# Filling matmuls at both ends of a pipelined graph network, and two attention normalisations moved from DVE to ACT

## The edit

Four things are changed together. (1) The attention vectors of the four heads are loaded as one row and spread over the partitions by four f32 matmuls with a vector of ones; the head weights come in four DMAs; DVE does the 16 dot products at the very start, ahead of the masks. (2) TensorE's HEAD and TAIL get pieces F: each F is two fp32r matmuls of 512 columns into a free bank, whose result nobody reads (42 in HEAD, 31 in TAIL). (3) The probabilities of the two single-head attentions (stages B and D) are normalised by two ACT activations with a scale each, in place of two DVE multiplications each. (4) All HEAD and TAIL strings are new; of ORDER only ACT's string changes, by one B and one D for the two new pieces.

```diff
 HEAD = {
-    "pe": "AAAAAAAAAAAAXAABABBBBABBBBAAXBABXAAAAAAAASBAACBBBCBABBCCAXBCACBBACBAAAACCAAACCAAC",
+    "pe": "SFFFFFFFFFAFAFFFFFFFFFFFFFFFFAAFFFAFFAAAAAAAAFABBABBAFFFBBBFAAFBBBAFXAAAAAABAAFBBBBAABCACCCBCCBAAFXABBCBACABACACCXAAAAFCXFA",
...
 ORDER = {
     "pe": "BABBDBCADBCDXCDBCBCACABCDBBDABDAACACACCAADAADCA",
     "dve": "DCBABADBBDXBADDDBBDCCCCAACCBCAABBBDDABABDADABDACAABADCCCDCDBDA",
-    "act": "XBADBBCABDCBAACCBDABAADCABBADADCDAABCCCDAACAAAAAACBD",
+    "act": "XBADBBCABDCBBAACCBDABAADCABBADADCDAABCCCDAADCAAAAAACBD",
...
 TAIL = {
-    "pe": "BBBBADBCADBDBDCCACACDBCBBDADBAACACACAADCCAACDBBBDCBDBCDDCBCBCCDBBBCDCCDABCCCDDCDCCDCDDCCCDDCCDCCDCDDDDDDDDDD",
+    "pe": "BABBDCBACBCDDDBCBACADCBDABBACAABAADACCAACCDCDFBBCDBCBDCDCBDCCBFDCDFBBBDFFFCCBCDCDFCFFFFCFFFDCCCDCCDDDDFCCCDFCCFFCDDFFDFDADDFFFFFDDFDFFFFDD",
...
-                sp.dma_start(raw_wh, io["w_heads"].rearrange("h (c p) n -> p h c n", p=P)).then_inc(raw_heads, 16)
-                yield
-                sp.dma_start(raw_a, io["a_heads"].rearrange("(a h) (k n) -> a h k n", a=1, k=2).broadcast_to([P, H0, 2, D])).then_inc(raw_att, 16)
+                sp.dma_start(row_a, io["a_heads"].rearrange("(a h) n -> a h n", a=1)).then_inc(raw_att, 16)
+                w_h = io["w_heads"].rearrange("h (c p) n -> p h c n", p=P)
+                for h in range(H0):
+                    sp.dma_start(raw_wh[:, h:h + 1], w_h[:, h:h + 1]).then_inc(raw_heads[h], 16)
+                    if h == 1:
+                        yield
...
+            def normalise(g, e, twice, den, ready, done):
+
+                act.wait_ge(ready, g + 1)
+                for t in range(T):
+                    last = sc_.activation(twice[:, t, :, :], bc(e[:, t:t + 1, :], [P, 2, NODES]), ACT.Copy, scale=den[:, 0, t:t + 1])
                 last.then_inc(done, 1)
...
                 exps(g, lg2, rmax2, rden2, row_max2_ready, exp2_ready)
                 yield
+                normalise(g, lg2, lg2d, rden2, row_sum2_ready, prob2_ready)
+                yield
...
                 exps(g, lg3, m3, d3, row_max3_ready, exp3_ready)
                 yield
+                normalise(g, lg3, lg3d, d3, row_sum3_ready, prob3_ready)
+                yield
...
+                ve.memset(ones[:, :], 1.0).then_inc(ones_set, 1)
+                dve.wait_ge(att_spread, H0)
+                for h in range(H0):
+                    dve.wait_ge(raw_heads[h], 16)
+                    dot_products(att_dots, [(raw_wh[:, h, c, :], raw_a[:, h, k, :], wa[:, c, k * H0 + h:k * H0 + h + 1])
+                                            for c in range(C) for k in range(2)], junk, 4 * h)
+                yield
                 dve.wait_ge(pool_set, 10)
...
                 dve.wait_ge(exp2_ready, g + 1)
-                ch.add(ve.reciprocal(rden2[:, 0, :], rden2[:, 0, :]))
-                yield
-                ch.wait()
-                for t in range(T):
-                    last = ve.tensor_scalar(lg2d[:, t, :, :], bc(lg2[:, t:t + 1, :], [P, 2, NODES]), rden2[:, 0, t:t + 1], None, ALU.mult)
-                    if t < T - 1:
-                        ch.add(last)
-                last.then_inc(prob2_ready, 1)
+                ve.reciprocal(rden2[:, 0, :], rden2[:, 0, :]).then_inc(row_sum2_ready, 1)
+                yield
                 yield
...
+                pe.wait_ge(ones_set, 1)
+                pe.wait_ge(raw_att, 16)
+                for h in range(H0):
+                    te.matmul(psum[:, 2 + h, :], ones[0:1, :], row_a[:, h, :], start=True, stop=True).then_inc(att_spread, 1)
                 yield from ()
+
+            def spare(tail, times):
+
+                if tail:
+                    RA.acquire(pe, groups, 0)
+                else:
+                    pe.wait_ge(pool_set, 10)
+                bank = RA.bank(0) if tail else RD.bank(0)
+                for n in range(times):
+                    if n:
+                        yield
+                    for k in range(2):
+                        te.matmul(bank.rearrange("p (a n) -> p a n", a=4), ident[:, :],
+                                  bc(ident[:, :].rearrange("p (a n) -> p a n", a=1), [P, 4, P]), start=True, stop=True)
```

More of the change, by code:

```diff
@@ L37 @@
 HEAD = {
-    "pe": "AAAAAAAAAAAAXAABABBBBABBBBAAXBABXAAAAAAAASBAACBBBCBABBCCAXBCACBBACBAAAACCAAACCAAC",
[L39 to L42, removed]
+    "pe": "SFFFFFFFFFAFAFFFFFFFFFFFFFFFFAAFFFAFFAAAAAAAAFABBABBAFFFBBBFAAFBBBAFXAAAAAABAAFBBBBAABCACCCBCCBAAFXABBCBACABACACCXAAAAFCXFA",
+    "dve": "SSSAAASAASAAASAAAAAAABAABABBBABBSAAAAAAAABASABABABBBBABBCBBBABXASBACBCCAABCCCACBAXABBBABBACXAXBAABAABCCCAC",
+    "act": "ASAAAASAASASAAXAAAAAAAAXAASAXBBBBABBABAABAAAAABAABAAAAAAABBABBAXBCBABBCSCCAABAAAABCAAABBCCACBACCAAABAAACA",
+    "pool": "SAAAAAXAAABBABXBAAAABAAABCBCBAAAAAXCX",
+    "sp": "SSXSXSXSXXABXBAXCAX",
 }
@@ L53 @@
 TAIL = {
-    "pe": "BBBBADBCADBDBDCCACACDBCBBDADBAACACACAADCCAACDBBBDCBDBCDDCBCBCCDBBBCDCCDABCCCDDCDCCDCDDCCCDDCCDCCDCDDDDDDDDDD",
[L55 to L58, removed]
+    "pe": "BABBDCBACBCDDDBCBACADCBDABBACAABAADACCAACCDBCDFBBCDBCBDCDCBDCCBFDCDFBBBDFFFCCBCDCDFCFFFFCFFFDCCCDCCDDDDFCCCDFCCFFCDDFFDFDADDFFFFFDDFDFFFFDD",
+    "dve": "DCABBABDDBABDDBDBDCAACCCABACCACABBABADADABBDDCADBABCDCDCBDCDCDBBBDBDBDDDCDCBBCCCCCBDDDDBBBDCBBBDCBCBCDDCCDDDCCDDDCDCDCCACDCDDDCDCDCDCDDDDDDDDDDDDDDDDDD",
+    "act": "DBACBBABBCDBAACCBADDAABDDAACAABBAABADAACCDCDCACABACDBCDBBBBDCBCCDBDBDCDBBCADDCDCCCBBCCDCDCCDDCCDDDCCDCCDDCDDDDDDDDDDD",
+    "pool": "ABACBDBBCAAADABBACCBDCBDCCCDDCDD",
+    "sp": "CBDBCCDDAD",
 }
@@ L80, in series, with pipeline @@
         yield from stage
-def pipeline(eng, key, groups, setup, x, a, b, c, d):
+def pipeline(eng, key, groups, setup, x, a, b, c, d, spare=None):
     end = groups - 1
+    fill = [{"F": spare(n, order[key].count("F"))} if spare else {} for n, order in enumerate((HEAD, TAIL))]
     take(HEAD[key], S=setup(), X=series(x(0, True), x(1), x(2), x(3)), A=series(a(0, True), a(1), a(2)),
-         B=series(b(0, True), b(1)), C=c(0, True))
+         B=series(b(0, True), b(1)), C=c(0, True), **fill[0])
     with eng.Fori(4, groups) as g:
@@ L90, in pipeline @@
     take(TAIL[key], A=a(end), B=series(b(end - 1), b(end)), C=series(c(end - 2), c(end - 1), c(end)),
-         D=series(d(end - 3), d(end - 2), d(end - 1), d(end)))
+         D=series(d(end - 3), d(end - 2), d(end - 1), d(end)), **fill[1])
 class Banks:
@@ L289, in build_program @@
         eps = sb("eps", [P, 1], F32)
+        ones = sb("ones", [1, P], F32)
         xt1 = sb("xt1", [P, 2, C, G], F32R)
@@ L306, in build_program @@
         raw_wp = work[:, late:late + 2048].rearrange("p (k c n) -> p k c n", k=4, c=C)
-        raw_a = work[:, late + 2048:late + 4096].rearrange("p (h k n) -> p h k n", h=H0, k=2)
+        row_a = work[0:1, late + 2048:late + 4096].rearrange("p (h n) -> p h n", h=H0)
         raw_wf = work[:, late + 2048:late + 3072].rearrange("p (k c n) -> p k c n", k=2, c=C)
@@ L316, in build_program @@
         psum = ctx.enter_context(nc.psum_tensor("psum", [P, 8, 512], F32))
+        raw_a = psum[:, 2:2 + H0, :].rearrange("p h (k n) -> p h k n", k=2)
         def ring(name, i, uses):
@@ L322, in build_program @@
         RA, RB, RC, RD = ring("a", 0, 11), ring("b", 2, 8), ring("c", 4, 11), ring("d", 6, 9)
-        raw_heads, raw_att, raw_out, raw_att2 = sem("raw_heads"), sem("raw_att"), sem("raw_out"), sem("raw_att2")
+        raw_heads, raw_att = [sem(f"raw_heads_{h}") for h in range(H0)], sem("raw_att")
+        ones_set, att_spread = sem("ones_set"), sem("att_spread")
+        raw_out, raw_att2 = sem("raw_out"), sem("raw_att2")
         raw_ffn, raw_proj, raw_msg, raw_last = sem("raw_ffn"), sem("raw_proj"), sem("raw_msg"), sem("raw_last")
@@ L374, in build_program @@
         prob2_ready = sem("prob2_ready")
+        row_sum2_ready, row_sum3_ready = sem("row_sum2_ready"), sem("row_sum3_ready")
         hid_hi = sem("hid_hi")
@@ L593, in setup @@
             def setup():
-                act.wait_ge(raw_heads, 16)
+                for loaded in raw_heads:
+                    act.wait_ge(loaded, 16)
                 sc_.activation(wh[0][:, :, :, :], raw_wh, ACT.Copy).then_inc(heads_rounded, 1)
@@ L624, in exps @@
                     last = sc_.activation(e[:, t, :], e[:, t, :], ACT.Exp, bias=peak[:, 0, t:t + 1], accum_out=den[:, 0, t:t + 1])
+                last.then_inc(done, 1)
+            def normalise(g, e, twice, den, ready, done):
+                act.wait_ge(ready, g + 1)
+                for t in range(T):
+                    last = sc_.activation(twice[:, t, :, :], bc(e[:, t:t + 1, :], [P, 2, NODES]), ACT.Copy, scale=den[:, 0, t:t + 1])
                 last.then_inc(done, 1)
@@ L797, in _, with dot_products @@
             ch_s.start(0)
-            def dot_products(sem, pairs, slots):
+            def dot_products(sem, pairs, slots, done=0):
                 for n, (w, a, out) in enumerate(pairs):
@@ L803, in dot_products @@
                     if n % len(slots) == len(slots) - 1:
```

(12 more changed lines are left out.)

## The program it belongs to

```python
def _gat_heads(x, adj, W, a):                      # layer 0: 4 heads, then again with 1 head
    Wh = einsum('bnf,hfo->bhno', x, W)
    f1 = einsum('bhno,ho->bhn', Wh, a[:, :O]); f2 = einsum('bhno,ho->bhn', Wh, a[:, O:])
    e = f1[:, :, :, None] + f2[:, :, None, :]
    e = where(e > 0, e, 0.01 * e)
    e = where(adj[None, None] > 0, e, -1e9)
    return einsum('bhnm,bhmo->bhno', softmax(e, axis=-1), Wh)

def layer0(x):
    h = elu(_gat_heads(x, adj, W_heads, a_heads)).transpose(0, 2, 1, 3).reshape(B, N, -1)
    out = elu(_gat_heads(h, adj, W_out[None], a_out[None])[:, 0])
    return layernorm(relu(out @ w1 + b1) @ w2 + b2 + out) * gamma + beta

def layer3(X):
    h = einsum('bnf,fo->bno', X, W)
    e = leaky_relu(h @ a[0] + swapaxes(h @ a[1], 1, 2), 0.2) + -1e9 * (1 - adj)
    return concatenate([einsum('bij,bjo->bio', softmax(e, -1), h), h], -1)

x = layernorm(x + layer0(x))
x = layernorm(x + layer1(x))   # 8-head dot-product attention, masked by adj
x = layernorm(x + layer2(x))   # deg * (x @ Wi + b) + adj @ (x @ Wj)
x = layernorm(x + layer3(x))
```

## The kernel as it stood

| | |
|---|---|
| time, median of 3 runs | 1375.51 us (1375.4 to 1376.41) |
| profiled execution, its own time | 1374.87 us |
| span of the profiled execution | 1373.1 us |
| TensorE matmul busy | 1243.5 us, 91% |
| DVE busy | 1113.6 us, 81% |
| ACT busy | 884.6 us, 64% |
| POOL busy | 559.4 us, 41% |
| mean granted TensorE clock | 0.973 |

### Its profile

One profiled execution on the slowest core, in us unless ns is written; L12 is line 12 of the kernel. 1 busy time (PEld: TensorE's weight loads), 2 busy tenths in 40 slices (PEclk: granted clock), 3 DMA queues, 4 the chain that ended last, 5 costly groups with the idle time before them and its releaser, 6 DMA issues.

```text
span 1373.1 us, 39083 instructions
## 1 busy us (share of the span) xinstructions
PE 1243.5 (91%) x13632; PEld 1160.1 (84%) x13632; DVE 1113.6 (81%) x2780; ACT 884.6 (64%) x2695; POOL 559.4 (41%) x507
## 2 busy tenths in 40 slices
PE   1677999999999999999999999999999999999874
PEld 1566999998988999999889999989889999998863
DVE  4556788888888888889888888898888888897653
ACT  2435667666777676766776767667776766667431
POOL 3223444444444434444344444444444344443310
PEclk9979999999999999999999999999999999999965
DMA  6110111111111101010111110111111011100000
GB/s 197 54 32 20 37 36 33 32 40 35 34 42 42 42 27 42 31 42 27 42 42 42 31 38 31 42 31 38 42 42 42 27 36 36 42 27 21 21 13 15
DMA packets 58859, 53.01 MB, mean 39 GB/s; under 512 B 4592, under 2 KB 58416, under 8 KB 58704
## 3 DMA queue, kind: packets, MB, share of 16 engines
q1 hardware_dynamic: 58336, 51.92, 12.8%
q0 software_dynamic: 496, 0.73, 0.3%
HBM read 40.05 MB, written 8.39 MB: 35 GB/s over the span
## 4 chain that ended last, share of the span: by engine, by line
PE 72%; issue 11%; POOL 6%; DVE 5%; ACT 4%; DMA 1%; POOLq 0%; ACTq 0%; SPq 0%; DVEq 0%
PE psum L1128 18%; PE psum L1129 16%; PE psum L1130 16%; POOL hid_lo L553 3%; POOL att_lo L550 3%; PE psum L1285 2%; PE psum L1244 2%; PE psum L1364 2%; PE psum L1348 2%; PE psum L1155 2%; PE psum L1166 2%; PE psum L1335 1%; PE psum L1175 1%; ACT att_hi L708 1%; PE psum L1143 1%
## 5 line engine op out<-in xcount | busy, mean ns | idle before, releaser
L533 POOL TENSOR_TENSOR heads_lo<-work,heads_hi 128x512 fp32r<-128x512 f32 x128 | 168.1, 1324 | 199.4 <-ACT heads_hi L677 199.4
L886 DVE TENSOR_SCALAR work<-work 128x256 f32<-128x256 f32 x256 | 165.7, 697 | 7.8 <-ACT work L685 5.3
L1128 PE MATMUL psum<-share,w_heads_hi 128*128 128x256 f32 x512 | 158.3, 309 | 5.0 <-DVE work L946 2.8
L1128 PE MATMUL psum<-w_out_hi,heads_hi 128*128 128x258 f32 x512 | 150.9, 295 | 0.2 <-POOL heads_lo L533 0.2
L1129 PE MATMUL psum<-w_out_lo,heads_hi 128*128 128x258 f32 x512 | 145.5, 284 | 0.0
L1130 PE MATMUL psum<-share,w_heads_lo 128*128 128x256 f32 x512 | 145.4, 284 | 0.0
L1130 PE MATMUL psum<-w_out_hi,heads_lo 128*128 128x258 f32 x512 | 145.3, 284 | 0.0
L1129 PE MATMUL psum<-share,w_heads_hi 128*128 128x256 f32 x512 | 145.3, 284 | 0.0
L668 ACT ACTIVATE work<-psum 128x512 f32<-128x512 f32 x128 | 76.2, 596 | 77.0 <-PE psum L1130 76.8
L872 DVE BATCH_NORM_STATS2 work<-work 128x6 f32<-128x256 f32 x320 | 119.2, 414 | 4.7 <-POOL work L583 1.5
L683 ACT ACTIVATE work<-work,eps 128x2 f32<-128x2 f32 x160 | 46.4, 290 | 93.5 <-DVE work L877 93.5
(11 more groups left out here) (206 smaller groups left out, 4534.2 us busy)
## 6 DMA issues: line engine op xcount, KB each, us to landing
work<-x_dram SPq DMA_DIRECT2D x64, 256.0 KB, 2.7
work<-xT_dram SPq DMA_DIRECT2D x32, 256.0 KB, 2.6
x_swapped<-x_dram SPq DMA_DIRECT2D x64, 128.0 KB, 2.9
out_dram<-work SPq DMA_DIRECT2D x32, 256.0 KB, 2.2
qkv<-qkv SPq DMA_DIRECT2D x64, 64.0 KB, 2.0
work<-w_heads_dram SPq DMA_DIRECT2D x1, 1024.0 KB, 5.7
work<-a_heads_dram SPq DMA_DIRECT2D x1, 1024.0 KB, 8.5
qkv<-w_out_dram SPq DMA_DIRECT2D x1, 1024.0 KB, 14.9
```

Source lines behind the costliest of these rows:

```text
L533: po.tensor_tensor(ht[1][:, C * h:C * h + C, :], hf[h % 2], ht[0][:, C * h:C * h + C, :].bitcast(F32), ALU.subtract).then_inc(ht_lo, 1)
L886: add[t](ve.tensor_scalar(dst[:, t, :], src[:, t, :], mv[:, t, 0:1], rs[:, t, 0:1], ALU.subtract, ALU.mult))
L1128: te.matmul(out, lhs[0], rhs[0], start=start, stop=False)
```

## Expected

TensorE was taken to bound the loop, while at both ends it waits and its clock falls. 1375.5 - 2 (start) - 4 (head clock) - 8 (tail clock) + 4 (loop) = 1365.5 us; predicted 1366 us, between 1353 and 1377 us.

## On the chip

The edit cost 0.9% of the run time.

The changed kernel takes 1387.95 us (median of 4 runs, 1387.21 to 1389.94) against 1375.95 us of the kernel before (4 runs, 1375.4 to 1376.41): ratio 1.009, 95% interval 1.0078 to 1.0102. It is slower by 12 us. The span of the profiled execution went from 1373.1 to 1388.1 us, and the mean granted TensorE clock rose from 0.973 to 0.99.

The account below looks back on a forecast made before the run.

Parts of the forecast that it names:

- the loop: In each pass, ACT's ELU exponential starts about 0.45 us later; charged 0.15 us a pass, 4 us in all.
- the slack of that chain: Behind the ELU exponential hang DVE and ACT's hid and hid_lo, whose slack was called nil.
- The way to the other side: 0.45 us goes whole into the wait for hid_lo, fills regain half the clock: 1380 us; slower by over 0.2%: 0.18.
- ACT's added work: In the loop, ACT gains four operations of about 0.3 us; two, with the reciprocal wait, come ahead of its exponentials.
- What DVE loses: In the loop, DVE loses 1.1 us of work a pass but isn't the bound.
- The ends: Start and end of the kernel: gains of 2, 4 and 8 us from an earlier start and a fuller TensorE clock.
- the earlier start: At the start, the weight dot products no longer queue behind the adjacency set-up and end 2 us sooner.
- the clock in the head: Fills keep TensorE warm: about 10 us between 60 and 120 us at half clock; with cold first matmuls, 4 us back.
- the clock in the tail: From 1280 us, about 54 us at half clock hold some 28 us of matmul; full clock saves 14, 8 on the chain.

## Looking back

### Why the prediction was wrong

**The main cause.** The change moved the normalisation of stage B's probabilities onto ACT, into the stretch of its queue that ends with the copy of the values v out of PSUM. TensorE may not open the banks of the eight-head scores before that copy. It comes 0.81 us later in each pass, 0.6 us of waiting for it is listed for TensorE where none was, and a pass takes 39.76 us in place of 38.95. Over 27 passes that is 21.9 us. With both normalisations put back on DVE and all else kept, the pass was 38.95 us again and the kernel took 1363.57 us, 1% less than the kernel before (1378.09 us beside it). With B's alone on ACT it took 1391.16 us, with the last attention's (stage D) alone 1362.27. With B's on ACT but the query copy, which stands in the same stretch, made 0.14 us shorter, the pass was 39.61 us. No run put B's two activations behind the copy of v.

**The step that failed: the loop.** The prediction charged the loop 0.15 us a pass, 4 us in all, where 0.81 us a pass was measured. It saw that the two activations and the wait for the reciprocal come ahead of ACT's exponentials. Then it followed one consumer only, the ELU exponential of the single-head attention with the chain to hid_lo behind it, and counted a delay of 0.45 us there. The prediction called the slack of that chain nil, and it was not. hid_lo is the low part of the ffn's hidden layer, and TensorE waits for it once a pass. In the kernel before, DVE's step behind the ELU exponential ended at 197.00 us (196.31 + 0.69), and ACT read its result only at 197.34, behind a copy for which it had waited for TensorE:

```profile
196.31 0.69 DVE L982 SCALAR_TENSOR_TENSOR work<-psum,work 128x512 f32<-128x512 f32 x1
...
197.34 0.62 ACT L708 ACTIVATE att_hi<-work 128x512 fp32r<-128x512 f32 x1
```

So hid_lo followed TensorE's scores and not the exponential: it comes 8.0 us behind the mask product that opens the scores in both kernels (194.88 to 202.92 us before, 193.12 to 201.17 us now), and the wait for it stayed at 24.8 us over 26 passes. The chain that had no slack passes through the instruction just ahead of the ELU exponential in the same queue, the copy of v. In the kernel before, the copy ended at 194.83 us (194.23 + 0.60), and TensorE's mask product began at 194.88. That is the same 0.05 us as in the changed kernel (193.07 and 193.12 us), where TensorE waits for the copy. No wait is listed for such a pair while TensorE's earlier products still count as running.

**The way to the other side.** The prediction's strongest case for a slower kernel was that the 0.45 us goes whole into the wait for hid_lo and the fills bring back only half of the clock, 1380 us. Its direction was right. The wait it named did not move, though, and the real growth of the pass was nearly twice as large.

**ACT's added work.** "About 0.3 us" for one operation was right: two take 0.60 us from the start of the first to the next instruction. On top came 0.34 us for the reciprocal: ACT's own exponentials, DVE's reciprocal and ACT's product now follow one another, with ACT idle in between. That makes 0.94 us at ACT, where the prediction had a delay of 0.45 and charged 0.15. The Trainium skill, ScalarE: Activation LUTs, section "Rules for kernel authors", advises VectorE for a plain multiplication. The trace agrees: DVE took 0.48 us for the same two products (at 191.07 us of the kernel before), ACT 0.69.

**Stage D's normalisation.** It costs nothing on ACT: passes of 38.95 us, and 1362.27 us against 1363.57 with both on DVE. Its two activations fill 0.60 us in which ACT had waited for TensorE. On DVE it had cost nothing either. What DVE loses was rightly given no value; the prediction put it at 1.1 us a pass, and DVE's busy time fell by 0.8 (1115.2 to 1090.6 us over 32 groups).

**The ends.** The prediction counted 2 us for the earlier start, 4 for the clock in the head and 8 for the clock in the tail, 14 us in all. With both normalisations on DVE the rest of the change gained 14.5 us in timed runs (1378.09 to 1363.57) and 11.5 us between the profiles, so the sum held roughly. The first product with x started 2.3 us sooner when the fills were left out (18.24 to 15.94 us), and 1.5 us sooner behind them. Leaving out the fills cost 9.2 us in timed runs (1372.72 us), 8.6 us between the profiles: 3.4 us up to POOL's third hid_lo, where the loop's even passes begin, and 5.4 us behind the last of them. The head's term rests on a misreading: "about 10 us" between 60 and 120 us at half clock are 20 us by the windows of the kernel before (granted clock 0.69, 0.84 and 0.96 in the three stretches of 20 us), counted as its 54 us at the end are. In the changed kernel the gain was smaller: its third hid_lo came at 161.41 us (161.31 with B's normalisation alone on ACT), in place of 157.78 with both on DVE. So stage B's normalisation cost 3.6 us in the head too.

### What to carry to other kernels

Before work is put into an in-order engine's queue, list every instruction behind it up to the engine's next idle time, and ask of each who starts on its result or on the buffer that it frees, and how much later that one starts now. Here the copy ended 0.05 us ahead of its consumer, and no wait showed it. An engine that is busy 64% of the time can still be full for 5.5 us in the middle of a pass (189.34 to 194.83 us, ACT of the kernel before); the share says nothing about room there, and the same two instructions were free in another place of the same queue.

Filling the idle time of TensorE at the ends of a pipeline with matmuls that nobody reads is worth trying where the granted clock falls there: 73 fills of about 0.46 us gave 9.2 us of 1372.7. Those in front of waiting work delay it: here by 0.8 us at the start.

### What the runs showed of the hardware that was not expected

A loop that leaves TensorE idle only in short pieces can lose the clock. With two more activations ahead of the copy of v, in the one execution taken, TensorE's longest wait in a pass was 1.1 us, and it was busy 37.96 of 40.34 us; all the same the granted clock was 0.96 in every second pass, which took 41.6 in place of 40.34 us. In the pass from 1142.49 us the clock was 1.00 up to 1176 us and 0.79 in the last 8 us. The third line is the same stretch of the next pass, which kept the clock:

```profile
1170.00:1176.00 6.00, 4.89 (x64) 4.04 (x62) 2.98 (x10) 5.56 (x26) 1.04 (x1) 1.00 0.00 0
1176.00:1184.00 8.00, 8.00 (x104) 7.30 (x95) 6.53 (x11) 5.27 (x10) 1.27 (x1) 0.79 0.18 49
...
1211.58:1217.58 6.00, 4.89 (x64) 4.04 (x62) 2.97 (x10) 5.56 (x26) 1.04 (x1) 1.00 0.00 0
```

TensorE was busy for 4.89 us of 6 in both, so what it did just before does not tell the two passes apart, and why the clock falls in every second one stays open. By the Trainium skill, TensorE: Matmul & The Clock Gate, section "HAM oscillation — how this bites in real kernels", the clock can fall and return once in each turn of a loop. The trace agrees with such a return, here in every second turn and with far shorter waits than that section's example has. So a wait added in the loop can cost twice: 17 us as idle time and 16 us through the clock.
